# Four operand transfers moved to GpSimd's queue, a reordered cross-attention chain and added unused products in a transformer block

### What does this kernel compute?

```python
def _attn_core(q, k, v, ...):            # 16 heads of 8 features
    w = einsum('bhqd,bhkd->bhqk', q, k) / sqrt(8)
    # self: causal mask; cross: additive mask tril(k=2), plus the scorer's bias
    return einsum('bhqk,bhkd->bhqd', softmax(w), v)

def attn_ref(h):
    a = core(*split(layer_norm(h) @ c_attn_w + c_attn_b), causal)
    h = h + a @ attn_proj_w + attn_proj_b
    q = layer_norm(h) @ q_attn_w + q_attn_b          # cross-attention
    k, v = split(encoder @ x_kv_w + x_kv_b)          # the same tokens for all
    h = h + core(q, k, v, scorer_bias) @ x_proj_w + x_proj_b
    return h + gelu(layer_norm(h) @ fc_w + fc_b) @ mlp_proj_w + mlp_proj_b

def ffn_ref(x):                                       # 8 experts, top 2, and a shared one
    ...
x = x + norm(attn_ref(norm(x)))
x = x + norm(ffn_ref(norm(x)))
```

### What does the change do?

GpSimd issues four of the first piece's twelve operand transfers (two of the keys' mid part, one of the queries' lo part, one of the keys' lo part), which SyncE (two) and ScalarE (two) issued before. SyncE issues the nine `b2_rows` transfers after the remaining `max_rows` instead of ahead of them. The cross-attention's input transposes, queries and, with them, the wait ahead of the context's transposes stand one head sooner on TensorE; its norm is computed as (x - mean) * rstd, so that a small operation on VectorE and one on GpSimd are gone, and VectorE does `normalise_context` and `output_moments` one head sooner. TensorE gets further products whose results nobody reads: eight float32 ones ahead of the first scores, one in each head of attention 0 instead of in every second, and one for the even heads of the opening too.

```diff
--- before.py
+++ after.py
@@ -259,8 +259,9 @@
             return a
 
         sq, sk, xq = split("sq"), split("sk"), split("xq")
-        sq_dma = [signal(f"sq_dma_{p}", 16 * 6) for p in range(len(PIECES))]
-        sk_dma = [signal(f"sk_dma_{p}", 16 * 6) for p in range(len(PIECES))]
+        sq_dma = [signal(f"sq_dma_{p}", 16 * (6 if p else 5)) for p in range(len(PIECES))]
+        sk_dma = [signal(f"sk_dma_{p}", 16 * (6 if p else 3)) for p in range(len(PIECES))]
+        pool_dma = signal("pool_dma", 16 * 4)
 
 
         xq_ps, xq_dma = signal("xq_ps", 1), signal("xq_dma", 16 * 6)
@@ -279,16 +280,18 @@
         o_ps, h_sb = signal("o_ps", 1), signal("h_sb", 1)
         h1b_ready, h2b_ready = signal("h1b_ready", 1), signal("h2b_ready", 1)
 
-        def norm(n, tiles):
+        def norm(n, tiles, mean=True):
             a = Names()
             a.tiles = tiles
             a.stats, a.aggr = signal(n + "_stats", tiles), signal(n + "_aggr", tiles)
-            a.var_eps, a.rstd, a.nb = signal(n + "_var_eps", 2), signal(n + "_rstd", 1), signal(n + "_nb", 1)
+            a.var_eps, a.rstd = signal(n + "_var_eps", 2 if mean else 1), signal(n + "_rstd", 1)
+            if mean:
+                a.nb = signal(n + "_nb", 1)
             a.out = signal(n + "_out", tiles)
             return a
 
 
-        n_cross, n_mlp = norm("n_cross", UT), norm("n_mlp", UT)
+        n_cross, n_mlp = norm("n_cross", UT, False), norm("n_mlp", UT)
         n_post, n_z, n_end = norm("n_post", UT), norm("n_z", UT), norm("n_end", NB)
         x3T_ps, x3T_sb = signal("x3T_ps", 1), signal("x3T_sb", 1)
         fc_ps, gelu = signal("fc_ps", NC), signal("gelu", NC)
@@ -577,10 +580,6 @@
             sp.wait_ge(filled.sem, Q0_FILLED)
             self_part(sq.hi, 0, q_op, q_parts, 0, Q_SLOTS, sq_dma)
             self_part(sq.mid, 0, q_op, q_parts, 1, Q_SLOTS, sq_dma)
-            self_part(sq.lo, 0, q_op, q_parts, 2, Q_SLOTS, sq_dma)
-            sp.wait_ge(k_filled.sem, 1)
-            self_part(sk.lo, 0, k_op, k_parts, 2, K_SLOTS, sk_dma)
-
             sp.wait_ge(filled.sem, Q1_FILLED)
             self_part(sq.hi, 1, q_op, q_parts, 0, Q_SLOTS, sq_dma)
             sp.wait_ge(k_filled.sem, 2)
@@ -628,13 +627,13 @@
                 if g < 4:
                     bulk(g - 1, wmlp_all[:], w_mlp)
 
+            for r in range(2 * (UNITS + 2) + 1, 2 * ATTENTIONS):
+                max_rows(r)
             sp.wait_ge(b2_split.sem, 4)
             for s in range(3):
                 for t in range(3):
                     row = (3 * s + t) * EXPERTS
                     sp.dma_start(b2_rows[row:row + EXPERTS, :], b2_parts[:, t, :]).then_inc(b2_dma.sem, 16)
-            for r in range(2 * (UNITS + 2) + 1, 2 * ATTENTIONS):
-                max_rows(r)
             store_out(A)
             store_half(B2ND, 1)
             store_half(B2ND, 0)
@@ -737,8 +736,14 @@
                                        ALU.mult, ALU.add).then_inc(n.out.sem, 1)
 
             def cross_input(u):
-                unit_rstd(n_cross, tiny2, u)
-                unit_input(n_cross, x2_tm[:, half_tiles(u)], h1[:, tiles(u)], tiny2[:, :, half_tiles(u)], u, x2T_ps)
+                t, mv = tiny2[:, :, half_tiles(u)], mv2[:, half_tiles(u)]
+                rsqrt(n_cross.var_eps.done(u), t[:, 0], t[:, 1], n_cross.rstd)
+                if u:
+                    pool.wait_ge(*x2T_ps.done(u - 1))
+                pool.wait_ge(*n_cross.rstd.done(u))
+                for b in range(UT):
+                    pool.tensor_scalar(x2_tm[:, half_tiles(u)][:, b, :], h1[:, tiles(u)][:, b, :], mv[:, b, 0:1], t[:, 1, b:b + 1],
+                                       ALU.subtract, ALU.mult).then_inc(n_cross.out.sem, 1)
 
             def mlp_input(u):
                 unit_rstd(n_mlp, tiny3, u)
@@ -776,6 +781,12 @@
                 pool.wait_ge(*(n_last.out.done(0) if j else n_end.out.done(j)))
                 pool.tensor_tensor(out_of(j)[:, own], out_of(j)[:, own], x_all[:, pair_tiles(j)][:, own],
                                    ALU.add).then_inc(o_ready.sem, 2 - j)
+
+            def first_slots(made, op, parts, n, part_slots):
+                own, (first, step, count) = piece_columns(0), part_slots[n]
+                pool.wait_ge(*made.done(0))
+                for slot in range(first, first + step * count, step):
+                    pool.dma_start(op[:, A, :, own][slot::PLACES], parts[:, A, n, own]).then_inc(pool_dma.sem, 16)
 
             identities()
             half_masks()
@@ -787,6 +798,10 @@
             fill(q_op[:, A, :, T:NT].bitcast(F32), 0.0)
             assert FILLED[0] == Q1_FILLED
             input_rstd(LAST_PIECE)
+            pool.wait_ge(k_filled.sem, 1)
+            first_slots(sk.mid, k_op, k_parts, 1, K_SLOTS)
+            first_slots(sq.lo, q_op, q_parts, 2, Q_SLOTS)
+            first_slots(sk.lo, k_op, k_parts, 2, K_SLOTS)
             pool.wait_ge(*sk.lo.done(1))
             fill(q_op[:, B2ND].bitcast(F32), 0.0)
             assert FILLED[0] == Q2_FILLED
@@ -1065,7 +1080,6 @@
             act.wait_ge(k_filled.sem, 1)
             key_slots(sk.hi, 0, 0)
             input_T(1)
-            key_slots(sk.mid, 0, 1)
             high_queries(1)
             high_keys(1)
             input_T(LAST_PIECE)
@@ -1337,7 +1351,8 @@
                     dve.wait_ge(*n.out.done(u - 1))
                 dve.wait_ge(*n.aggr.done(u))
                 dve.tensor_scalar(t[:, 0], mv[:, :, 1], EPS, None, ALU.add).then_inc(n.var_eps.sem, 1)
-                dve.tensor_scalar(t[:, 2], mv[:, :, 0], -1.0, None, ALU.mult).then_inc(n.var_eps.sem, 1)
+                if cross(g):
+                    dve.tensor_scalar(t[:, 2], mv[:, :, 0], -1.0, None, ALU.mult).then_inc(n.var_eps.sem, 1)
 
             def attention_statistics(g):
                 for tile in range(UT):
@@ -1564,9 +1579,9 @@
                 ahead = g * H + LEAD
                 maxima(ahead, ahead + 5)
                 whole_maxima(max_round(g + 1, 0))
-                maxima(ahead + 5, ahead + 7)
+                maxima(ahead + 5, ahead + 6)
                 normalise_context(g - 1)
-                maxima(ahead + 7, ahead + 12)
+                maxima(ahead + 6, ahead + 12)
                 attention_output(g - 1)
                 maxima(ahead + 12, ahead + 13)
                 whole_maxima(max_round(g + 1, 1))
@@ -1574,9 +1589,8 @@
                 output_tile_statistics(g - 1, 1)
                 output_tile_moments(g - 1, 0)
                 output_tile_moments(g - 1, 1)
-                maxima(ahead + 13, ahead + 14)
                 output_moments(g - 1)
-                maxima(ahead + 14, ahead + 16)
+                maxima(ahead + 13, ahead + 16)
 
             normalise_context(LAST - 1)
             dve.wait_ge(loaded_wide.sem, WIDE)
@@ -1728,6 +1742,8 @@
                 elif h == 0 and (j == 0 or b == 0):
                     pe.wait_ge(*sq_dma[b if j == 0 else LAST_PIECE].done(0))
                     pe.wait_ge(*sk_dma[b if j == 0 else LAST_PIECE].done(0))
+                    if g == 0:
+                        pe.wait_ge(*pool_dma.done(0))
                 if n == UNITS * H:
                     pe.wait_ge(xk_dma.sem, XK_DMAS)
                 if n >= 3:
@@ -1793,7 +1809,7 @@
 
                 key_waits(g, h)
                 query_waits(n)
-                if g == 0 and h % 2 == 0:
+                if g == 0:
                     keep_warm(score_bank(n), 1, identb[:], all_masks[:, 0:T])
                 key_early(g, h)
                 query_late(n)
@@ -2017,10 +2033,13 @@
             def query_beside_unused(n):
 
                 query_waits(n)
+                rest = own_rows(n + 1)
                 if n % 2:
-                    rest = own_rows(n + 1)
                     pe.wait_ge(sq.f.sem, 1)
                     pe.matmul(ps[:, 3, :], identb[rest], all_masks[rest], start=True, stop=True)
+                elif n > HEADS:
+                    pe.wait_ge(xv_set.sem, 2)
+                    pe.matmul(ps[:, 2, :], identb[rest], all_masks[rest], start=True, stop=True)
                 query_late(n)
                 query_early(n)
                 query_mask(n, 0)
@@ -2042,6 +2061,7 @@
             query_and_key_projections(1)
             value_projection(1)
             input_T(LAST_PIECE)
+            keep_warm(MAX_BANKS[0], 8, identf[:], identf[:])
             pe.wait_ge(shaped.sem, IDENTITY_B)
             pe.wait_ge(masks_in.sem, 16)
             pe.wait_ge(*x1T_sb.done(LAST_PIECE))
@@ -2077,15 +2097,16 @@
                 if g >= 2:
                     pe.wait_ge(*h_sb.done(g - 2))
                 max_rows(2 * g + 1)
-                steps(g, 0, 3)
+                steps(g, 0, 2)
                 if 2 <= g < UNITS + 2:
                     cross_input_T(g - 2)
-                elif g >= UNITS + 2:
+                steps(g, 2, 3)
+                if g >= UNITS + 2:
                     mlp_input_T(g - UNITS - 2)
-                steps(g, 3, 5)
+                steps(g, 3, 4)
```

(4 more changed lines are left out.)

### Where does the old version spend its time?

How to read it: one execution, slowest core, us unless ns; L and a number is a source line. 1 busy time by engine, 2 the same in 40 slices (tenths; PEclk the granted TensorE clock), 3 DMA queues, 4 the chain that set the end, 5 groups by cost and what they waited for, 6 DMA issues and landing times.

```text
span 214.3 us, 5880 instructions; the slowest of 8 cores (209.5 to 214.3 us)
## 1 busy us (share of the span) xinstructions
PE 182.1 (85%) x2141; PEld 130.4 (61%) x2141; DVE 158.5 (74%) x527; ACT 129.5 (60%) x273; POOL 87.8 (41%) x192
## 2 busy tenths in 40 slices
PE   5857879699999899989989789987989998899960
PEld 5843656356656556556555454755765986687850
DVE  7975788468867878788787351395893799799993
ACT  6423964567796677867767378775659233545311
POOL 6606469513237457385684541143230124002213
PEclk9996999889999999999999699999999999999997
DMA  4554243323433112030200000000000000000101
GB/s 135 139 130 109 59 133 106 92 56 114 154 135 78 45 41 79 8 83 9 63 21 6 8 9 6 3 2 0 5 0 0 3 2 0 0 0 3 49 2 49
DMA packets 15332, 10.36 MB, mean 48 GB/s; under 512 B 2126, under 2 KB 14920, under 8 KB 15304
## 3 DMA queue, kind: packets, MB, share of 16 engines
q1 hardware_dynamic: 13912, 9.20, 15.5%
q10 hardware_dynamic: 1392, 0.79, 1.3%
HBM read 3.71 MB, written 0.52 MB: 20 GB/s over the span
## 4 chain that ended last, share of the span: by engine, by line
PE 42%; DVE 18%; ACT 11%; SPq 8%; POOL 8%; issue 8%; DMA 2%; DVEq 0%; ACTq 0%; POOLq 0%
PE ps L1842 8%; PE ps L1655 6%; PE ps L1776 5%; SPq L540 4%; SPq L635 4%; PE ps L1923 4%; PE ps L2033 3%; DVE h L1527 3%; ACT probs L945 3%; PE ps L1646 3%; PE ps L1787 3%; DVE rowmax L1278 2%; PE ps L1651 2%; POOL tiny L693 2%; DVE acc_fm L1527 2%
## 5 line engine op out<-in xcount | busy, mean ns | idle before, releaser
L1278 DVE TENSOR_REDUCE rowmax<-ps 128x3 f32<-128x384 f32 (+1 forms) x128 | 66.6, 557 | 26.4 <-PE ps L1753 26.3
L945 ACT ACTIVATE probs<-ps 128x384 f32<-128x384 f32 (+1 forms) x128 | 56.5, 490 | 22.0 <-PE ps L1787 21.9
L1753 PE MATMUL ps<-identb,masks 64*128 64x128 bf16 x256 | 34.9, 222 | 0.0
L1787 PE MATMUL ps<-identb,masks 64*128 64x128 bf16 x256 | 33.6, 219 | 0.0
L1034 ACT ACTIVATE silu_a<-ps,w_ffn 128x512 f32<-128x512 f32 x17 | 11.5, 682 | 17.0 <-PE ps L1954 16.3
L1984 PE MATMUL ps<-w_ffn,hT 128*128 128x128 f32 x144 | 20.2, 280 | 1.1 <-DVE hT L1491 0.5
L1984 PEld LDWEIGHTS ps<-w_ffn,hT 128*128 128x128 f32 x144 | 18.7, 191 | 3.6 <-DVE hT L1480 1.1
L1753 PEld LDWEIGHTS ps<-identb,masks 64*128 64x128 bf16 x256 | 19.7, 97 | 0.6
L1787 PEld LDWEIGHTS ps<-identb,masks 64*128 64x128 bf16 x256 | 18.7, 96 | 1.0
L1739 PE MATMUL ps<-k_op,q_op 64*128 64x256 bf16 x64 | 17.1, 288 | 2.3 <-DMA k_op<-k_parts 2.3
L1776 PE MATMUL ps<-q_op,k_op 64*128 64x256 bf16 x64 | 17.9, 280 | 1.2 <-ACT probs L945 1.2
(11 more groups left out here) (229 smaller groups left out, 460.8 us busy)
## 6 DMA issues: line engine op xcount, KB each, us to landing
w_ffn<-w_experts SPq DMA_DIRECT2D x3, 579.0 KB, 5.5
xq_op<-q_parts SPq DMA_DIRECT2D x24, 64.0 KB, 2.2
q_op<-q_parts SPq DMA_DIRECT2D x12, 64.0 KB, 2.0
q_op<-q_parts SPq DMA_DIRECT2D x6, 128.0 KB, 2.5
k_op<-k_parts SPq DMA_DIRECT2D x6, 128.0 KB, 2.5
wmlp_all<-w_mlp SPq DMA_DIRECT2D x3, 172.0 KB, 3.8
k_op<-k_parts SPq DMA_DIRECT2D x7, 64.0 KB, 2.0
xk_op<-silu_a SPq DMA_DIRECT2D x6, 64.5 KB
```

Source lines behind the costliest of these rows:

```text
L945: act.activation(probs[:, four % 2, h % 4, 0:width], key_bank(g, h)[:, 0:width], ACT.Exp).then_inc(exp.sem, 1)
L1278: dve.tensor_reduce(rowmax[:, g % 2, :, column_of(h)], scores, AX.X, ALU.max).then_inc(s_max.sem, 1)
L1753: last = pe.matmul(blocks, mask_q[own_rows(h), s], unit_columns(h), start=False, stop=s == 1, skip_group_check=True)
L1787: last = pe.matmul(blocks, mask_k[own_rows(h), s], unit_columns(h), start=False, stop=s == 1, skip_group_check=True)
```

### How fast was the old version?

| | before |
|---|---|
| time, median of 3 | 217.47 us (214.28, 217.52, 217.47) |
| profiled execution, its own time | 216.03 us |
| its span, slowest core (core 1) | 214.3 us (cores 209.5 to 214.3) |
| TensorE busy, granted clock on core 1 | 182.1 us (85%), 0.970 of full speed |
| VectorE, ScalarE, GpSimd busy | 158.5, 129.5, 87.8 us |
| chain that ended last | PE 42%, DVE 18%, ACT 11%, SPq 8%, POOL 8% |

### Faster or slower?

Run time went up by 1.4%.

The changed kernel takes 218.76 us (median of 5 runs, 217.22 to 220.38) against 216.9 us for the kernel before on the same chip; the ratio is 1.0138, with a 95% interval of 1.0087 to 1.0189. The forecast was 212.8 us with a range up to 217.0, so both the direction and the range missed.

What follows compares the result with a forecast made beforehand. TensorE sets the pace through the attentions, waiting in two places on queues issuing transfers. 0.6 + 1.4 + 2.7 + 0.4 - 0.4 = 4.7 us takes 217.47 to about 212.8 us, range 209.5 to 217.0.

Steps and rivals of the forecast that it cites:

- one term of the sum: Attention 0: the extra warming products cost 0.4 us, where TensorE is already busy.
- the eight unused products hold the clock in the opening: Before the first scores: eight unused products fill half of TensorE's 2.26 us idle time, so the clock should hold.
- The opening's start: First scores, at 17.33 us: sharing transfer issues between three queues brings operands to about 16.7; 0.6 us gained.
- The opening's clock: Last piece's projections, 3.06 us at the lower clock: should take about half once the clock holds; 1.4 us gained.
- The b2_rows: Turn to attention 6: maxima's transfers issued first remove TensorE's 1.24 us idle and about 1.5 us slow clock; 2.7 us gained.
- The cross chain: Cross-attention: its chain, a head sooner and one small GpSimd operation shorter, gains 0.4 us.
- the faulty term: Attention 0: the 0.4 us cost given to the extra warming products on a busy TensorE.
- the four gains: Opening: 0.6 us from sooner operands, 1.4 from faster projections; attention 6: 2.7 from maxima's transfers first; cross-attention: 0.4.

### Why was the prediction wrong?

It forecast 212.8 us from 217.5, as a sum of 4.7 us gained. Measured was 1.4% slower.

**The main cause is one term of the sum, which had 0.4 us against it: the unused product added to every second head of attention 0.** With those eight products taken out again and all else left in, the changed kernel went from a ratio of 1.0138 (1.0087 to 1.0189) to 0.993 (0.9885 to 0.9976), about 2.1%, or 4.5 us of 216.9. The two ratios come from different rounds, each against the kernel before; the plain medians, 218.76 and 216.31 us, lie 2.5 us apart. At the high clock the products cost what was roughly foreseen: attention 0 takes 18.17 instead of 17.49 us. The step that failed was to price them at that clock only. In attention 0 TensorE has about 2.7 us of idle time, 1.7 us of it a wait for GpSimd's chain of small operations, and this is what pays for a stretch of low clock: with one product in two heads, 6 to 7 us at 1.2 GHz lengthened the attention by 0.1 to 0.5 us and brought its idle time down to 0.2 to 0.4 us. The added products use up that idle time (0.5 to 0.6 us of it is left at the high clock, and 0.1 on the slowest core), and the same stretch then cost 2.1 us, one of 9.6 to 10.2 us 3.2 to 3.6 us. The slowest core sets the time, and it is one of those whose clock falls there: on the three cores of the changed kernel that had low clock from 27 to 28 us on, attention 0 took 21.6 to 21.7 us and those cores ended at 213.3 to 215.4 us, against 211.2 to 211.5 on the four whose clock stayed high until the last 6 us; the eighth lost its time in attention 1, with low clock from 52.6 us on, and ended at 214.1.

How much the eight products cost depends on what else is in the kernel. Without the eight products ahead of the first scores and those added for the opening's even heads, taking them out gave 0.6% (from 1.0062 to 1.0005, each within some 0.5%), and the kernel before with all added products lost 0.5% (1.0046, 0.9999 to 1.0092). All three go the same way, but only the first is clear of noise, so the size is not settled between 0.5 and 2.1%. Why the opening's products, which alone do no harm (0.993), double the loss beside them is open.

**That the eight unused products hold the clock in the opening** was right: none of the 32 cores in four kernels with them had low clock at 17 to 19 us, and 32 of the 56 in the seven kernels without them had. (The same four kernels also have the products for the opening's even heads, which come behind the first scores.) The products in attention 0, for which the sum had a cost and no effect on the clock, moved the falls: with one in every head no core had low clock setting in at 38 to 43 us, against 28 of 56 with one in two, but 21 of 32 had it at 26 to 33 us, against 17 of 56. Fewer cores fell in attention 0 (21 of 32 against 45 of 56), for longer: 5.5 us of low clock per core against 4.4. The Trainium skill, on its page "TensorE: Matmul & The Clock Gate" (section "Part 1: The HAM clock gate"), says that the gate sets the clock by how busy the engine has been recently; the opening agrees with that, while attention 0, busier than before, shows fewer falls but more low clock in all.

**The opening's start, 0.6 us sooner,** did not come. The first scores start at 17.3 us in the median, against 17.1 before. GpSimd began the last issue 0.9 us sooner than SyncE had, but its transfer took 2.6 to 3.4 us to land instead of 2.1 to 2.2, and on seven of the eight cores it was the last to land before the scores. The kernel before with GpSimd's transfers and the changed norm ran at 1.013 (1.005 to 1.021), and with the b2_rows moved as well at 1.0066 (1.0033 to 1.0099), so in those two the transfers and the norm are a loss. That it comes from more cores with low clock at 17 to 19 us (13 of 16 in these two, 10 of 24 in the three kernels with neither these transfers nor the opening's products) fits these traces but was not isolated. Where the cross order was changed too, it was 3 of 8 and nothing was lost (1.0005, 0.9953 to 1.0058), and 6 of 8 with the products in the heads besides (1.0062).

**The opening's clock, 1.4 us,** was right in kind: the projections took 1.98 us instead of 3.06. But only two of the eight cores of the kernel before had lost this time at all.

**The b2_rows, 2.7 us:** SyncE issued these nine transfers ahead of the one with the row maxima that attention 6 needs. That was right in mechanism and wrong in size. With only those moved behind, attention 6 got shorter by about 0.3 us at the high clock and the time stayed the same (0.9997, 0.9957 to 1.0036). The 2.7 us had been read off the slowest core, where the wait was 1.5 us and low clock followed it; on a core at the high clock the wait was 0.70 us.

**The cross chain, 0.4 us gained,** had the wrong sign at the high clock: attentions 2 to 6 took 65.9 us with that change alone, against 64.8. The forecast counted a small GpSimd operation of 0.20 us as saved; but (x - mean) * rstd takes GpSimd 0.80 us for each of a sequence's two tiles where the old form took 0.45, so the input came later and TensorE, now there a head sooner, waited 0.54 us for it. With this norm and the order as before, attention 4 took 13.5 to 13.6 us, against 13.25 before and 13.7 with both, so the norm accounts for about 0.3 of those 0.45 us. In the time of the whole kernel this stayed unclear (0.9981, 0.9929 to 1.0034), and so did putting the order back in the changed kernel.

So even without the faulty term the sum was too large: the kernel without those eight products gained 0.7%, about 1.5 us, where the other terms said 5.1 us. Three of the four gains were measured on the one core whose clock had fallen three times before its last microseconds. What stays open is why low clock that sets in at 26 to 33 us lasts 10.2 us on eight cores with one product in every head, where with one in two it lasted 6.8 us on 15 cores and 13.7 us on two.

### What carries over to other kernels?

Idle time on the busiest engine is not always waste: where its clock may fall, the idle time in front of another engine's chain is what absorbs it, so a product nobody reads is to be priced at the low clock too, and put only into a gap that precedes a fall and has no work queued behind it. On eight cores, read a stall on several of them before it goes into a sum; the slowest core's rows hold its own bad luck with the clock, and repairing that is worth what the next slowest core allows. Moving transfers to another queue shortens nothing if the last one, issued sooner, lands no sooner. And a formula with one operation fewer is a gain only when the operations that are left take no longer: read their durations.

### What did the runs show of the hardware?

- The same program, in the same execution, has cores whose clock never falls before the last 10 us and cores with 10 us at 1.2 GHz in one piece; in the changed kernel they end at 211.2 and 215.4 us.
- GpSimd issued transfers of 64 KB at 0.53 to 0.79 us each, much like SyncE's 0.6 us; in the changed kernel its last one took 2.6 to 3.4 us from issue to landing, where SyncE's last one had taken 2.1 to 2.2.
- On GpSimd a tensor_scalar operation on 128x128 float32 took 0.80 us as subtract and multiply, with the mean and rstd from two tiles, and 0.45 us as multiply and add, with both from one.
- Eight float32 products of 128 columns show as 16 matmuls and took 1.95 us.
- The measured time is longer than the slowest core's span by 1.7 us in all kernels without the eight products ahead of the scores (1.68 to 1.79 in 67 runs of the kernel before), and by 2.0 to 2.3 us on average, up to 3.0, in the four that have them. So about 0.5 us of the loss lies outside the spans. The kernel with only the products in the heads shows 1.7, so it goes with the opening's products; no trace shows where this time is spent.
